# Query and key work of the second batch moved from the prologue into the first attention steps

**Trace summary.** One profiled execution on the slowest core, in us unless ns is written; L12 is line 12 of the kernel. 1 busy time (PEld: TensorE's weight loads), 2 busy tenths in 40 slices (PEclk: granted clock), 3 DMA queues, 4 the chain that ended last, 5 costly groups with the idle time before them and its releaser, 6 DMA issues.

```text
span 572.1 us, 9445 instructions
## 1 busy us (share of the span) xinstructions
PE 544.4 (95%) x3156; PEld 219.8 (38%) x3156; DVE 478.0 (84%) x873; ACT 416.2 (73%) x726; POOL 210.6 (37%) x406
## 2 busy tenths in 40 slices
PE   8975999999999999999999999999999899999994
PEld 3343522333323333333333333333233366666654
DVE  3997999898998988989989889898834488888865
ACT  6444646878878788788787887887787666666672
POOL 0666601254343432533334425310621133333322
PEclk9997999999999999999999999999999999999999
DMA  8969604202302212023021130304100010000001
GB/s 279 354 156 239 158 16 152 63 7 61 66 6 61 44 28 62 7 61 65 9 60 40 31 63 6 62 8 99 33 7 11 13 32 21 19 20 20 20 18 38
DMA packets 25648, 36.00 MB, mean 63 GB/s; under 512 B 5504, under 2 KB 19200, under 8 KB 25600
## 3 DMA queue, kind: packets, MB, share of 16 engines
q1 hardware_dynamic: 25600, 35.41, 24.3%
HBM read 24.45 MB, written 8.52 MB: 58 GB/s over the span
## 4 chain that ended last, share of the span: by engine, by line
PE 84%; DVE 9%; issue 3%; ACT 2%; DMA 1%; POOL 1%; POOLq 0%; DVEq 0%; ACTq 0%; SPq 0%
PE psum L522 22%; PE psum L508 21%; PE psum L493 19%; PE psum L581 8%; PE psum L610 5%; PE psum L569 2%; PE psum L479 2%; PE psum L598 2%; DVE mx L825 2%; DVE resid L805 2%; DVE probs L805 1%; DMA stage<-nmT 1%; PE psum L469 1%; PE psum L460 1%; ACT probs L734 1%
## 5 line engine op out<-in xcount | busy, mean ns | idle before, releaser
L825 DVE TENSOR_REDUCE mx<-psum 128x1 f32<-128x512 f32 x512 | 320.3, 683 | 36.3 <-PE psum L493 34.4
L758 ACT ACTIVATE probs<-psum 128x512 f32<-128x512 f32 x512 | 273.8, 596 | 74.9 <-PE psum L508 73.5
L493 PE MATMUL psum<-stage 96*128 96x512 bf16 x512 | 192.1, 382 | 7.3 <-DVE mx L825 3.6
L508 PE MATMUL psum<-stage 99*128 99x512 bf16 x512 | 192.4, 382 | 1.8 <-ACT probs L758 1.6
L522 PE MATMUL psum<-probs,vst 128*32 128x512 f32 x1024 | 140.5, 605 | 0.0
L508 PEld LDWEIGHTS psum<-stage 99*128 99x128 bf16 x512 | 49.4, 97 | 149.8 <-ACT probs L758 94.3
L493 PEld LDWEIGHTS psum<-stage 96*128 96x128 bf16 x512 | 49.6, 98 | 70.8 <-DVE mx L825 38.8
L581 PE MATMUL psum<-wT,stage 128*128 128x512 bf16 x256 | 58.2, 379 | 1.4 <-ACT osb L718 0.8
L1046 POOL TENSOR_TENSOR tq<-tsign 128x512 bf16<-128x512 bf16 x12 | 13.9, 1156 | 73.3 <-ACT tsign L768 73.3
L522 PEld LDWEIGHTS psum<-probs,vst 128*32 128x32 f32 x1024 | 20.7, 108 | 45.4 <-ACT probs L758 33.8
L1078 POOL TENSOR_SCALAR ve<-mv 128x1 f32<-128x1 f32 x16 | 6.4, 401 | 85.1 <-DVE mv L943 85.1
(11 more groups left out here) (88 smaller groups left out, 561.3 us busy)
## 6 DMA issues: line engine op xcount, KB each, us to landing
stage<-qk_parts SPq DMA_DIRECT2D x32, 192.0 KB, 3.6
stage<-qk_parts SPq DMA_DIRECT2D x32, 128.0 KB, 4.0
qk_parts<-part SPq DMA_DIRECT2D x8, 384.0 KB, 5.0
qk_parts<-wT SPq DMA_DIRECT2D x8, 384.0 KB, 4.7
early<-x_t SPq DMA_DIRECT2D x4, 512.0 KB, 8.2
attn<-w_gu SPq DMA_DIRECT2D x1, 2048.0 KB, 14.1
stage<-qk_parts SPq DMA_DIRECT2D x32, 64.0 KB, 4.0
resid<-x SPq DMA_DIRECT2D x2, 1024.0 KB, 7.0
```

Of the source, the lines that this page charges most:

```text
L493: pe.matmul(scores[turn_of(m)], qst[0:KROWS, kk, h, t * P:(t + 1) * P], kst[0:KROWS, kk, h, half * CH:(half + 1) * CH], start=True, stop=T ...
L508: pe.matmul(scoresT[bank_of(i, m)], kst[0:KROWS + MROWS, kk, h, key * P:(key + 1) * P], qst[0:KROWS + MROWS, kk, h, c * CH:(c + 1) * CH], ...
L758: act.activation(probs[:, m % 8, :], scoresT[bank_of(i, m)], ACT.Exp, scale=SCALE).then_inc(exp_done, 1)
L825: dve.tensor_reduce(mx[:, h, c // 2, c % 2:c % 2 + 1], scores[turn_of(m)], AX_X, ALU.max).then_inc(sc_used, 1)
```

**Timings so far.**

| | before |
|---|---|
| median of 3 runs | 573.1 us (572.46 to 573.95) |
| profiled execution, time | 573.86 us |
| profiled execution, span | 572.1 us |
| TensorE (PE) busy | 544.4 us, 95% |
| VectorE (DVE) busy | 478.0 us, 84% |
| ScalarE (ACT) busy | 416.2 us, 73% |
| GpSimd (POOL) busy | 210.6 us, 37% |

**Reference program.**

```python
# x: (2, 1024, 256) f32; 16 heads of 16; rotary position encoding on q and k
q, k, v = proj(Wq, bq), proj(Wk, bk), proj(Wv, bv)      # (B, 16, S, 16) each
q, k = _apply_rope(q, sin2, cos2), _apply_rope(k, sin2, cos2)
attn = softmax(einsum('bhqd,bhkd->bhqk', q, k) / 4)
out = einsum('bhqk,bhkd->bhqd', attn, v)                # heads joined, then @ Wo + bo
x = layernorm(x + out)
# FFN: ternary-quantised bf16 weights, 1024 hidden
gate, up = split(einsum('bsd,hd->bsh', x, ternary(w_gate_up)))
hn = rms_norm(silu(gate) * up)
x = layernorm(x + einsum('bsh,dh->bsd', hn, ternary(w_proj)))
```

**Patch.** The blocks are taken in the order 0, 2, 1, 3, so that the first eight steps need batch 0 alone. The prologue makes only the four units of batch 0 as before. The raw projections of batch 1 are made on TensorE in the prologue too, copied out of PSUM with their bias by ScalarE into `raw`, and rotated and split later by GpSimd and ScalarE: unit 4 in the prologue and step 0, units 5 to 7 in steps 1 to 3; their stores follow in steps 1 to 4. The v of batch 0 is projected between and behind the units of the prologue, the v of batch 1 in step 0. The loads of `w_p`, `b_o` and `w_o` are issued behind the first stack loads. The quantisation runs in steps 3 to 14 instead of 1 to 12, and the load of the residual input and the addition of `b_o` to it move to step 5 and steps 7 to 10.

```diff
 INVERT_AT = (3, 8, 13)
 FIRST_STEP = 8
-AHEAD = 3
 WARM = 2
-EARLY_V = 6
 HALF = ST // 2
 MROWS = 3
-LOOP_STEPS = 12
-assert LOOP_STEPS == NTCH and LOOP_STEPS % BUFS == 0
+TERN_STEP = 3
+assert TERN_STEP + NTCH < PAIRS
+BLOCKS = (0, 2, 1, 3)
+NOW = PROJ // B
+V_LATE = {0: (1, 12), 1: (3, 13), 2: (5, 14), 3: (7, 15)}
...
+        flat_probs = probs[:].rearrange("p m t -> p (m t)")
         rot = [z.rearrange("p (n e t) -> p n e t", n=2, e=2) for z in
-               quarters(probs[:].rearrange("p m t -> p (m t)"), resid[:].rearrange("p t n -> p (t n)"))]
+               (flat_probs[:, 0:4 * CH], flat_probs[:, 4 * CH:8 * CH], stage[:, 4 * CH:8 * CH], early[:, 0:4 * CH])]
+        raw = resid[:].rearrange("p t n -> p (t n)").rearrange("p (n e t) -> p n e t", n=NOW, e=2)
         part = [z.rearrange("p (r e t) -> p r e t", r=3, e=2) for z in quarters(part01, wT)]
         vst = sb("vst", [P, 2, ST, 2, 32], F32)
...
+        def rot_of(n):
+            return rot[n % 3] if n < NOW else rot[3]
+        def v_unit(n):
+            return n if n < 4 else n + 8
...
                                  ).then_inc(rden_loaded, 16)
-            for n in range(4):
+            for n in range(NOW):
                 store_parts(n)
             for m in range(4):
                 sp.wait_ge(stored[m], 32)
-            load_stack(0, 0)
-            for n in range(4, 8):
-                store_parts(n)
-                if n == 4:
-                    load_stack(1, 0)
-            for m in range(4):
-                sp.wait_ge(stored[m], 64)
-            load_stack(2, 0)
+            load_stack(0, BLOCKS[0])
+            load_stack(1, BLOCKS[0])
+            sp.dma_start(wraw_p.rearrange("p (r n) -> p r n", n=F),
+                         w_p.rearrange("(r p) n -> p r n", p=P)).then_inc(ld_tern, 16)
+            sp.dma_start(bo[:], b_o.broadcast_to([P, D])).then_inc(ld_res, 16)
+            sp.dma_start(wo[:], w_o.rearrange("(k p) n -> p k n", p=P)).then_inc(ld_wo, 16)
...
             def step(i, k, at):
-                last = (i - 1, (k - 1) % BUFS, at(-1)) if exists(i - 1) else None
+                last = (i - 1, (k - 1) % BUFS, BLOCKS[at(-1)]) if exists(i - 1) else None
                 if last:
                     move_out(*last, 0)
                 if exists(i):
                     move_rows(2 * i + 1, k, 1)
...
+                    if i + BUFS - 1 == PAIRS // B:
+                        for m in range(4):
+                            sp.wait_ge(stored[m], 64)
+                    load_stack((k - 1) % BUFS, BLOCKS[at(BUFS - 1)])
                 if last:
                     move_out(*last, 1)
                 if exists(i + 1):
                     move_rows(2 * i + 2, (k + 1) % BUFS, 0)
-                if isinstance(i, int) and i == 0:
+                if 1 <= i <= 4:
+                    store_parts(i + 3)
+                if i == 5:
+                    sp.wait_ge(late_terms, 2 * NOW)
                     for half in range(2):
                         tokens = slice(half * S, (half + 1) * S)
                         sp.dma_start(resid[:, half * ST:(half + 1) * ST], x[tokens].rearrange("(t p) n -> p t n", p=P)
                                      ).then_inc(ld_res, 16)
-                if isinstance(i, int) and i == LOOP_STEPS + 1:
+                if i == PAIRS - 3:
...
-                    mm.then_inc(proj, 1)
-            def project_v(t):
-                n, g = t // 2, t % 2
-                if g == 0:
-                    ge(pe, v_copied, n - 1)
-                for kt in range(KT):
-                    mm = pe.matmul(vp[n % 2][:, g * D:(g + 1) * D], xT[:, t // 4, kt, t % 4 * P:(t % 4 + 1) * P],
-                                   wv[:, kt, :], start=(kt == 0), stop=(kt == KT - 1))
-                if g == 1:
-                    mm.then_inc(vproj, 1)
+                        mm = pe.matmul(out_bank[:, g * D:(g + 1) * D], xT[:, t // 4, kt, t % 4 * P:(t % 4 + 1) * P],
+                                       wv[:, kt, :], start=(kt == 0), stop=(kt == KT - 1))
+                return mm
+            def early_unit(j):
+                ge(pe, unit_used, j - 1)
+                out_bank = bank(6 + j % 2)
+                if j < 4:
+                    project_v(j, out_bank).then_inc(unit, 1)
+                else:
+                    project_qk(NOW + (j - 4) // 2, (j - 4) % 2, out_bank).then_inc(unit, 1)
+            def late_v(i, s):
+                for n, (slot, j) in V_LATE.items():
+                    if i == 0 and slot == s:
+                        pe.wait_ge(unit_used, j)
+                        pe.wait_ge(rows_copied, 2 if s > 2 else 1)
+                        project_v(4 + n, bank(7)).then_inc(unit, 1)
...
                 ge(pe, rows_copied, n)
+                if n < 3:
+                    pe.wait_ge(unit_used, (12, 13, 15)[n])
                 pe.transpose(turn, negm128[:, h], eyeb[:]).then_inc(negmT, 1)
...
-            pe.wait_ge(ld_v, 32)
-            pe.wait_ge(proj_used, PROJ - 1)
-            for t in range(4):
-                project_v(t)
+            project_now(0)
+            project_now(1)
+            early_unit(0)
+            project_now(2)
+            early_unit(1)
+            project_now(3)
+            for j in range(2, 8):
+                early_unit(j)
+            pe.wait_ge(proj_used, NOW)
             for m in range(-TILES, -FIRST_STEP):
                 max_scores(0, 0, m, lambda d: 0)
-                since = m + TILES - AHEAD
-                if since == -1:
-                    for t in range(4, EARLY_V):
-                        project_v(t)
-                if since > 0 and since % 2 == 1 and EARLY_V + since // 2 < NT:
-                    project_v(EARLY_V + since // 2)
+                if m % 3 == 0 and -TILES + 2 <= m < -TILES // 2 - 2:
+                    early_unit(8 + (m + TILES - 2) // 3)
                 if m == -TILES // 2 + 3:
                     pe.wait_ge(consts, 3)
-                    pe.wait_ge(proj_used, PROJ)
                     turn_negm(0, 0)
-            pe.wait_ge(v_copied, PROJ)
             pe.wait_ge(ones, 2)
...
                 return x.rearrange("p e t -> p (e t)")
-            def copy_v(n):
-                act.wait_ge(vproj, n + 1)
-                act.activation(v[:, :, 2 * n:2 * n + 2, :].rearrange("p k g n -> p g k n"),
-                               vp[n % 2].rearrange("p (g k n) -> p g k n", g=2, k=KT), ACT.Copy).then_inc(v_copied, 1)
-            for n in range(PROJ + 1):
-                if n == PROJ:
-                    copy_v(1)
-                if n > 0:
-                    act.wait_ge(rest, n)
-                    act.wait_ge(rest_odd, n)
-                    act.activation(two(part[(n - 1) % 4][:, MID[0]]), two(rot[(n - 1) % 4][:, 1]), ACT.Copy).then_inc(mid, 1)
-                if n == PROJ - 1:
-                    copy_v(0)
-                if n < PROJ:
+            def evacuate(j):
+                act.wait_ge(unit, j + 1)
+                if 4 <= j < 12:
+                    n, e = (j - 4) // 2, (j - 4) % 2
+                    act.activation(raw[:, n, e], bank(6 + j % 2), ACT.Identity, bias=bqk[:, (j - 4) % 4:(j - 4) % 4 + 1]
+                                   ).then_inc(unit_used, 1)
+                else:
+                    n, src = (j, bank(6 + j % 2)) if j < 4 else (j - 8, bank(7))
+                    act.activation(v[:, :, 2 * n:2 * n + 2, :].rearrange("p k g n -> p g k n"),
+                                   src.rearrange("p (g k n) -> p g k n", g=2, k=KT), ACT.Copy).then_inc(unit_used, 1)
+            def high_part(n):
+                if n < NOW:
                     act.wait_ge(rotated_even, n + 1)
                     act.wait_ge(rotated_odd, n + 1)
-                    ge(act, stored[n % 4], 32 * (n // 4))
-                    act.activation(two(part[n % 4][:, HIGH[n % 2]]), two(rot[n % 4][:, 0]), ACT.Copy).then_inc(high, 1)
+                else:
+                    act.wait_ge(late_rotated, 2 * (n - NOW) + 2)
+                    act.wait_ge(stored[n % 4], 32)
+                act.activation(two(part[n % 4][:, HIGH[n % 2]]), two(rot_of(n)[:, 0]), ACT.Copy).then_inc(high, 1)
+            def mid_part(n):
+                if n < NOW:
+                    act.wait_ge(rest, n + 1)
+                    act.wait_ge(rest_odd, n + 1)
+                else:
+                    act.wait_ge(late_rest, n - NOW + 1)
+                act.activation(two(part[n % 4][:, MID[0]]), two(rot_of(n)[:, 1]), ACT.Copy).then_inc(mid, 1)
             def cast_weights(n):
-                act.wait_ge(ld_tern, 32)
+                act.wait_ge(ld_tern, 16 if n < 4 else 32)
                 cols = slice(n * TERN // 6, (n + 1) * TERN // 6)
...
-                if n == PROJ - 1:
-                    copy_rows(0, 0)
-                copy_v(n)
-                cast_weights(n - 2)
+            act.wait_ge(ld_b, 16)
+            high_part(0)
+            evacuate(0)
+            mid_part(0)
+            high_part(1)
+            evacuate(1)
```

(219 more changed lines are left out.)

19 lines of the change are left out of this document (5 added, 14 removed).

**Predicted.** The prediction took TensorE (95% busy) to bound the kernel in the steps, VectorE close behind, and the prologue to be serial. Its sum was 573.1 - 5.4 + 1.8 = 569.5 us, range 564.5 to 573.0 us.

**Effect.** Slower: a run takes 3.4% more time than it did.

| | before | after |
|---|---|---|
| median of 4 runs | 573.2 us (572.46 to 573.95) | 592.42 us (591.86 to 593.91) |
| ratio to before | | 1.0339, 95% interval 1.0315 to 1.0364 |
| span of the profiled execution | 572.1 us | 591.0 us |
| VectorE busy | 478.0 us, 84% | 462.6 us, 78% |
| GpSimd busy | 210.6 us, 37% | 245.2 us, 41% |

The kernel is 19 us slower; 569.5 us was forecast. These are the busy tenths of TensorE and VectorE in the kernel after and TensorE's granted clock, in 40 slices of 14.8 us.

The account below looks back on a forecast made before the run.

Parts of the forecast that it names:

- The first score tile at 45 to 46 us again: Prologue: batch 0's four rotations, split, store and read back are not shortened, so its first score tile stays near 46.18 us.
- the 5.4 us that were forecast for the prologue: Prologue: first transposed tile at about 63.5 us, 5.4 us earlier; 3 us from VectorE being free, some 2 us from reductions.
- 16.5 to 18 us instead of 19.8: Prologue: time from first score tile to transposed scores, 24 reductions, shorter with v mostly gone from between the tiles.
- TensorE has slack and I count 1 us: Step 0: four v units add 8.2 us on TensorE, but 40 reductions take VectorE 27.3 us; a loss of 1 us.
- The 0.8 us for ScalarE's and GpSimd's new work in steps 1 to 3: Steps 1 to 3: eight ScalarE copies of about 1 us, and GpSimd's float work slowing VectorE, lose 0.8 us.
- The strongest way to the other side: GpSimd delivers maxima late, each step waits 1 to 2 us, v units starve VectorE in step 0; kernel takes 575 us.
- The end: End of the kernel: otherwise the same, though quantisation ending in step 14 may hold the first weight transposes of step 15.

**Why the prediction was wrong.**

Forecast were 569.5 us and a faster kernel with a chance of 0.70; measured were 592.42 us, outside the range of 564.5 to 573.0. Main cause: with the rotations of batch 1 the change moved other work, and put it into in-order queues ahead of work that the path waits for. Three moves that only put such work elsewhere took back 6.7 us (585.77 us, with batch 0's v units and bias additions behind its rotations), 4.2 us (588.18 us, with batch 1's v units out of step 0) and 4.0 us (588.44 us, with the additions of `b_o` in a gap of GpSimd). They add up to 14.9 of the 19.2 us if they are independent; the three together were not run. None of them touched the 3.3 us of steps 1 to 4 and the 1.4 us behind the 25th copy of the maxima.

- **"The first score tile at 45 to 46 us again" failed.** It ran at 50.76 us. The prediction took the rotations' durations from the kernel before, in which GpSimd happened to be idle while VectorE added and subtracted the rotated terms; it did say that GpSimd's float work slows VectorE, but counted that for steps 1 to 3 alone. The change put bias additions between the rotations, and four VectorE operations took 1.75 and 2.6 us instead of 0.68, each ending about 0.55 us after a GpSimd operation did: 6 us of blocked time, 4.6 of them left at the end of the fourth rotation. With the v units and their bias additions behind the rotations the tile ran at 46.82 us and the first copy of the maxima 4.9 us earlier than in the kernel before (61.56 against 66.45 us), and the first transposed tile ran at 64.78 us instead of 68.91, so 4.1 of the 5.4 us that were forecast for the prologue were there to be had. The Trainium skill, page "SBUF — State Buffer", section "Who interferes with whom", says that VectorE and GpSimd share a port pair as an exclusive lock, and that a VectorE instruction with two SBUF inputs contends with a GpSimd one that reads SBUF. The trace agrees: the two kinds of operation that were blocked have two SBUF inputs, while the one that reads the projection from PSUM kept its 1.28 us in the changed kernel (at 17.20 us) beside a GpSimd operation that ran from 17.03 to 19.16 us.
- **"16.5 to 18 us instead of 19.8" for the 24 reductions was a little off.** It was 18.6 us from the first reduction at 51.38 us to the first transposed tile at 69.97 us. The mechanism, fewer v units between the tiles, was right, and its 1.2 us hardly made up for the 2.2 us by which VectorE started later (51.38 against 49.14 us). The term of 5.4 us, the whole gain, was thus -1.1 us. With the v units behind the rotations the same 24 reductions took 17.6 us (47.23 to 64.78 us), inside the range: TensorE had not idled ahead of them and its granted clock stood at 1.00 from 40 to 60 us, where in the changed kernel it was 0.50 from 44 to 54 us.
- **"TensorE has slack and I count 1 us" for the v units in step 0 failed worst: the stretch lost 9.2 us.** The sum compared totals: 40 reductions of 683 ns are more than TensorE's work. But TensorE was recorded busy for 23.8 of the 24 us from 76 to 100 us in the kernel before, so by that record there was hardly any slack to take. Without the units the stretch from the second to the fourth copy of the maxima took 22.71 us as before, with three of them, of 1.73 us each, 27.20 us. How they cost it is read from the trace and was not run: TensorE's queue is in order and only three score banks lie between it and VectorE, which stood idle 0.8 to 1.1 us behind each of these units. From 60 to 68 us, ahead of step 0, TensorE had been busy for 6.05 us and its granted clock then stood at 0.50 (1.2 GHz) for the next 8; with extra products put there it stayed at 1.00 and the kernel took 591.21 us, so the clock is the lesser part: 2.1 to 3.1 us of step 0 by the trace, 1.2 us by the time, since the prologue was 2.0 us longer in that run.
- **The additions of `b_o` were not in the sum and cost 4.7 us.** The prediction names them nowhere. In steps 7 to 10 they stood in front of the next split of the maxima, which began 3.5 us after these were ready, four times. Where they stood before, at the end of step 14, all sixteen ran on end for 11.0 us and held up one split by 1.7 us, and the two copies of the maxima there came 11.67 and 11.55 us after the one before instead of 11.47. The same additions a few places earlier in the same steps cost nothing: 91.73 us for this stretch, in the kernel before 91.73 us.
- **The 0.8 us for ScalarE's and GpSimd's new work in steps 1 to 3 were mis-sized; it was 3.3 us.** For 1.2 us of it the trace shows GpSimd: at the end of step 3 the making of the low part of the last late q and k unit (2.14 us) stood ahead of the split of the maxima, which began 3.7 us after they were ready. The other 2.2 us stand elsewhere: it took 12.4 us from the first to the second copy of the maxima of each step, before 11.47 us, and in it lies ScalarE's new copy of 1.06 us right behind its copy of the outputs (0.59 us), with TensorE waiting up to 1.4 us for a bank. That this order is the cause was not run; the load itself may be.
- **The strongest way to the other side named right mechanisms with a wrong size.** That GpSimd delivers the maxima late was the mechanism of the additions of `b_o`, a piece of work that was not named, and of step 3, which was; "the v units starve VectorE in step 0" came true with 4.5 us. The price given for all of it (575 us) was 17 us short of the result; the prologue's collision and the additions of `b_o` were not in it.
- **The end held.** The quantisation running to step 14 cost at most the 1.4 us that the kernel loses behind the 25th row copy.

**What to carry to other kernels.**

Work moved off a busy engine costs nothing only if it fits a gap of its new engine's queue in order, so look in the timeline for the wait into which it goes, and at what stands right behind it; a comparison of busy totals over a step is not enough when the engine that gets the work is busy all the time, or when three buffers are all that lies between two engines. When an operation moves to GpSimd, list which VectorE operations with two SBUF inputs run at that time, and price a blocked one as lasting until the GpSimd operation's end and some 0.55 us more, as here. Look for such operations in the profile of the kernel before too: there one of 0.68 us was recorded with 1.46 us beside GpSimd.

**What the runs showed of the hardware that was not expected.**

- A VectorE operation of 0.68 us was recorded with 1.75 and 2.6 us beside GpSimd additions and subtractions of 1.7 to 2.5 us, and ended 0.54 to 0.55 us after them. GpSimd's own bias addition was stretched as well, to 1.73 us from 1.27 us when it ran alone.
- The granted clock fell to 0.50 after a stretch of 8 us in which TensorE had been busy for 6.05 us, while it stayed at 1.00 in the kernel with that stretch filled.
- Runs with the same prologue differed in it: the first copy of the maxima came at 66.76 us in the changed kernel and at 68.95 us in the one that moved only the additions of `b_o`. The v unit that waits for `bv` ran at 13.38 us in the one and at 14.43 us in the other, the first score tile at 50.76 and at 51.66 us, and the granted clock, 0.50 at that tile in both, was back at 0.93 from 54 to 56 us in the one and still at 0.50 in the other. Two microseconds in this prologue are thus by themselves no effect of an edit, and the stretches behind it are the ones to compare.
